# Graph layer with routed experts: adjacency turned by quarters of columns, and a reordered hand-over to the experts

**Trace summary.** How to read it: one execution, slowest core, us unless ns; L and a number is a source line. 1 busy time by engine, 2 the same in 40 slices (tenths; PEclk the granted TensorE clock), 3 DMA queues, 4 the chain that set the end, 5 groups by cost and what they waited for, 6 DMA issues and landing times.

```text
span 261.6 us, 4580 instructions
## 1 busy us (share of the span) xinstructions
PE 210.0 (80%) x1547; PEld 177.2 (68%) x1547; DVE 193.5 (74%) x639; ACT 45.6 (17%) x96; POOL 154.7 (59%) x300
## 2 busy tenths in 40 slices
PE   1385963899999999999997875547875999999970
PEld 0364752688888878787886664435763899999970
DVE  0389999258999999999998675457776077777783
ACT  1133652000001010100101000000024724444400
POOL 8799999257898788797896311111320344444431
PEclk9999899599999999999999999988997799999996
DMA  7999999999999999999999999996000001111111
GB/s 170 249 219 210 209 203 210 209 209 210 210 209 209 210 208 209 210 208 210 209 210 208 210 236 235 270 258 122 0 0 0 3 16 47 43 40 43 41 46 54
DMA packets 27591, 41.01 MB, mean 157 GB/s; under 512 B 2720, under 2 KB 10544, under 8 KB 27568
## 3 DMA queue, kind: packets, MB, share of 16 engines
q0 software_dynamic: 18432, 33.56, 68.8%
q1 hardware_dynamic: 7776, 5.98, 8.2%
q10 hardware_dynamic: 1360, 1.18, 1.8%
HBM read 72.17 MB, written 2.10 MB: 284 GB/s over the span
## 4 chain that ended last, share of the span: by engine, by line
PE 36%; DVE 31%; DMA 21%; issue 6%; POOL 1%; DVEq 1%; ACTq 1%; POOLq 0%; ACT 0%
PE bank L631 16%; DMA adj<-in_adj_dram 16%; DVE adj_t L414 14%; PE bank L692 10%; DMA x_res<-in_x_dram 6%; PE bank L680 3%; DVE y_parts L422 3%; PE bank L681 3%; PE bank L682 3%; DVE x_res L424 3%; DVE x_res L437 2%; DVE x_res L442 1%; DVE bn L377 1%; DVE xn_lo L463 1%; DVE xs L458 1%
## 5 line engine op out<-in xcount | busy, mean ns | idle before, releaser
L631 PE MATMUL bank<-y_parts,adj_t 128*128 128x257 f16 x1024 | 124.0, 280 | 21.5 <-DVE adj_t L414 16.9
L631 PEld LDWEIGHTS bank<-y_parts,adj_t 128*128 128x128 f16 x1024 | 100.7, 100 | 42.5 <-DVE adj_t L414 21.6
L414 DVE STREAM_TRANSPOSE adj_t<-adj 128x512 uint32<-128x512 uint32 x128 | 82.8, 685 | 15.3 <-DMA adj<-in_adj_dram 15.3
L297 POOL DMA_DIRECT2D adj<-in_adj_dram x128 | 70.9, 566 | 1.0 <-issue 0.5
L335 POOL TENSOR_TENSOR var<-mv,eps_const 128x1 f32<-128x1 f32 x32 | 6.1, 191 | 55.3 <-DVE mv L453 55.3
L692 PEld LDWEIGHTS bank<-adj,adj_t 128*128 128x128 f32 x256 | 30.6, 192 | 1.1
L692 PE MATMUL bank<-adj,adj_t 128*128 128x128 f32 x256 | 30.7, 275 | 0.0
L247 ACT ACTIVATE xn_hi<-bank 128x512 fp32r<-128x512 f32 x7 | 4.2, 598 | 142.9 <-PE bank L640 142.9
L279 ACT ACTIVATE adj_t<-bank,b_sel 128x512 f32<-128x512 f32 x32 | 22.0, 689 | 27.0 <-PE bank L682 27.0
L613 PE MATMUL bank<-wg,xs 128*128 128x256 f32 x64 | 18.7, 443 | 7.9 <-DVE x_res L424 4.7
L613 PEld LDWEIGHTS bank<-wg,xs 128*128 128x128 f32 x64 | 13.4, 221 | 11.4 <-issue 5.4
(11 more groups left out here) (95 smaller groups left out, 207.7 us busy)
## 6 DMA issues: line engine op xcount, KB each, us to landing
adj<-in_adj_dram POOLq DMA_DIRECT2D x128, 256.0 KB, 19.3
out_dram<-adj SPq DMA_DIRECT2D x32, 64.0 KB
x_res<-in_x_dram SPq DMA_DIRECT2D x4, 256.0 KB, 6.1
x_res<-in_x_dram ACTq DMA_DIRECT2D x4, 256.0 KB, 10.2
adj<-in_L_ffn_W_dram SPq DMA_DIRECT2D x1, 1024.0 KB, 17.6
adj<-in_L_ffn_b_dram SPq DMA_DIRECT2D x1, 512.0 KB, 22.6
wg<-in_L_gnn_weight_dram ACTq DMA_DIRECT2D x1, 128.0 KB, 3.9
bg_all<-in_L_gnn_bias_dram SPq DMA_DIRECT2D x1, 64.0 KB, 11.6
```

The lines of the kernel that those rows point to most:

```text
L297: pool.dma_start(adj_16[s][L * q:L * q + L, :, :], adj_v[i // 2, i % 2, q]).then_inc(adj_in[s][q], 16)
L414: dve.transpose(adj_t[i % 4][:, :, m * L:m * L + L, :].rearrange("p b r e -> p b (r e)").bitcast(U32), adj_16[i % SLOTS][:, m, :].bitcast( ...
L631: mm = pe.matmul(p_agg[i % 4], adj_t[i % 4][:, t // 2, :, t % 2], y_parts[:, t, :], start=(t == 0), stop=(t == T - 1))
```

**Starting point.**

| what | value |
|---|---|
| median of three runs | 262.53 us (261.2 to 265.19) |
| the profiled execution's own time, and its span | 263.39 us, 261.6 us |
| TensorE busy | 210.0 us, 80% |
| VectorE busy | 193.5 us, 74% |
| GpSimd busy | 154.7 us, 59% |
| ScalarE busy | 45.6 us, 17% |
| adjacency transfers (queue q0) | 33.56 MB written, 68.8% of 16 engines' span |
| products of the blocks (line 631) | 1024, 124.0 us busy |
| turns (line 414) | 128, 82.8 us busy, 685 ns each |
| mean granted clock of TensorE | 0.952 |

**Computes.**

```python
# x: 4096 x 128 f32, adj: 4096 x 4096 int32 (0 or 1)
def gnn(x, adj, weight, bias):
    a = adj.astype(x.dtype)
    x1 = a @ x / a.sum(axis=1, keepdims=True)
    return concatenate([x1, x], axis=1) @ weight + bias

def ffn(x, Wr, br, W1, b1, W2, b2, gamma, beta):   # one sequence, 8 experts, F = 256
    routing = softmax(mean(x over tokens) @ Wr + br)
    routing = softmax(routing * scale)        # scale: min(1, capacity / expected load)
    top_w, top_i = top_k(routing, 2)          # the same two experts for every token
    out = sum over k of softmax(top_w)[k] * (gelu(x @ W1[top_i[k]] + b1) @ W2[top_i[k]] + b2)
    return layer_norm(out + x) * gamma + beta

x = x + gnn(layer_norm(x), adj, ...)
x = x + ffn(layer_norm(x), ...)
```

**Change tried.** A turn now takes a quarter of the columns from all four parts of a block, in place of one part with all columns, so that one turn completes what eight products need; the products wait for their own quarter. The last block's transfers are made in two halves of columns with semaphores of their own, eight transfers in place of four, and its turns wait half by half. On VectorE, the router's sum over the first seven groups stands ahead of the last block's normalisation. The copy of the bias b1 goes behind the low part of W1, and in the first group of the expert stage the products with the low part of W1 come after the four with its high part. The products that nobody reads ahead of the experts grow from 22 to 42.

```diff
--- before.py
+++ after.py
@@ -35,7 +35,7 @@
     LAST = T - 1
     SLOTS = 8
     DW = 2 * D + 1
-    FILL, WARM = 6, 22
+    FILL, WARM = 6, 42
 
     with ExitStack() as ctx:
         def sb(name, shape, dt=F32):
@@ -123,6 +123,7 @@
         x_in = [sem(f"x_in{h}") for h in range(2)]
         wg_in = sem("wg_in")
         weights_in = sem("weights_in")
+        last_in = [sem(f"last_in{k}") for k in range(Q)]
         consts_set = sem("consts_set")
         late_in = sem("late_in")
         adj_in = [[sem(f"adj_in{s}_{k}") for k in range(Q)] for s in range(SLOTS)]
@@ -293,6 +294,13 @@
                 s = i % SLOTS
                 if i >= SLOTS:
                     pool.wait_ge(turned, 4 * (i - SLOTS) + 4)
+                if i == LAST:
+                    for half, landed in ((0, adj_in[s]), (1, last_in)):
+                        cols = slice(half * QS // 2, (half + 1) * QS // 2)
+                        for q in (0, 2, 1, 3):
+                            pool.dma_start(adj_16[s][L * q:L * q + L, :, cols], adj_v[i // 2, i % 2, q][:, :, cols])\
+                                .then_inc(landed[q], 16)
+                    return
                 for q in (0, 2, 1, 3):
                     pool.dma_start(adj_16[s][L * q:L * q + L, :, :], adj_v[i // 2, i % 2, q]).then_inc(adj_in[s][q], 16)
 
@@ -405,15 +413,19 @@
                     dve.wait_ge(x_in[1], 16 * Q)
                 stats1(g)
 
-            def turn(i, m):
-                if m == 0:
+            def turn(i, k):
+                if k == 0:
                     for q in range(Q):
                         dve.wait_ge(adj_in[i % SLOTS][q], 16 * (i // SLOTS + 1))
+                if k == 2 and i == LAST:
+                    for q in range(Q):
+                        dve.wait_ge(last_in[q], 16)
                 if i >= 4:
                     dve.wait_ge(agg_done, i - 3)
                 dve.transpose(
-                    adj_t[i % 4][:, :, m * L:m * L + L, :].rearrange("p b r e -> p b (r e)").bitcast(U32),
-                    adj_16[i % SLOTS][:, m, :].bitcast(U32)).then_inc(turned, 1)
+                    adj_t[i % 4][:, 4 * k:4 * k + 4, :, :].rearrange("p b r e -> p b (r e)").bitcast(U32)
+                    .rearrange("p b (m c) -> p m b c", m=Q),
+                    adj_16[i % SLOTS][:, :, k * QS // 4:(k + 1) * QS // 4].bitcast(U32)).then_inc(turned, 1)
 
             def own_and_low_y(g):
                 dve.wait_ge(rstd1_done, g + 1)
@@ -484,8 +496,6 @@
                 if i == 20:
                     dve.wait_ge(weights_in, 16 * 6)
                     dve.tensor_scalar(route[:, WR_MEAN, :], wr[:, :], float(P) / N, None, ALU.mult).then_inc(chain, 1)
-            normalise(LAST)
-
             links = [4]
 
             def link(ins):
@@ -500,6 +510,7 @@
             dve.wait_ge(xnt_copied, NF - 1)
             link(dve.reduce_sum(row(REST_SUM, 1), col_sum[:, 0:NF - 1], AX.X))
             link(dve.tensor_scalar(row(WR_REST), row(WR_MEAN), row(REST_SUM, 1), None, ALU.mult))
+            normalise(LAST)
             dve.wait_ge(col_summed, 1)
             dve.scalar_tensor_tensor(row(WR_SUMS), row(WR_MEAN), p_col, row(WR_REST), ALU.mult, ALU.add).then_inc(wr_scaled, 1)
             low_part(NF - 2)
@@ -530,10 +541,10 @@
             for k in range(TOPK):
                 chosen.append(dve.value_load(top_idx[0:1, k:k + 1], min_val=0, max_val=E - 1))
                 dve.tensor_copy(w1_hi[:, k * F:k * F + F], w1_all[:, bass.ds(chosen[k] * F, F)]).then_inc(w1_ready, 1)
-                dve.tensor_copy(b1_sel[:, k, :], b1_all[:, bass.ds(chosen[k] * NC, NC)]).then_inc(b1_ready, 1)
                 dve.wait_ge(w1_ready, 2 * k + 1)
                 dve.tensor_tensor(w1_lo[:, k * F:k * F + F], w1_all[:, bass.ds(chosen[k] * F, F)],
                                   w1_hi[:, k * F:k * F + F].bitcast(F32), ALU.subtract).then_inc(w1_ready, 1)
+                dve.tensor_copy(b1_sel[:, k, :], b1_all[:, bass.ds(chosen[k] * NC, NC)]).then_inc(b1_ready, 1)
             dve.wait_ge(exp_done, 3)
             link(dve.reciprocal(row(INV_SUM, 1), row(SUM_3, 1)))
             link(dve.tensor_scalar(row(TOP_WEIGHTS, TOPK), row(EXP_3, TOPK), row(INV_SUM, 1), None, ALU.mult))
@@ -624,10 +635,11 @@
                     turn_x(g + 2)
 
             def aggregate(i):
-                pe.wait_ge(turned, 4 * i + 4)
                 if i >= 4:
                     pe.wait_ge(x2_done, i - 3)
                 for t in range(T):
+                    if t % (T // 4) == 0:
+                        pe.wait_ge(turned, 4 * i + t // (T // 4) + 1)
                     mm = pe.matmul(p_agg[i % 4], adj_t[i % 4][:, t // 2, :, t % 2], y_parts[:, t, :],
                                    start=(t == 0), stop=(t == T - 1))
                 mm.then_inc(agg_done, 1)
@@ -647,7 +659,7 @@
 
             def keep_busy(products):
                 for i in range(products):
-                    pe.matmul(bank[0][:, 0:2 * P], y_parts[:, i, 0:P], y_parts[:, i, 0:2 * P], start=True, stop=True)
+                    pe.matmul(bank[0][:, 0:2 * P], y_parts[:, i % T, 0:P], y_parts[:, i % T, 0:2 * P], start=True, stop=True)
 
             pe.wait_ge(y_lo_done, T)
             pe.wait_ge(self_added, T)
@@ -670,17 +682,24 @@
             keep_busy(WARM)
 
             def hidden(f, j):
+                cols = slice(f * FW, (f + 1) * FW)
                 pe.wait_ge(xn_lo_done, f + 1)
+                if f == 0:
+                    pe.wait_ge(w1_ready, 2 * j + 1)
                 for k in range(j * NC, j * NC + NC):
-                    if f == 0 and k % NC == 0:
-                        pe.wait_ge(w1_ready, 2 * j + 2)
+                    ks = slice(k * P, k * P + P)
                     if f >= 1:
                         pe.wait_ge(gelu_done, HC * f - HC + k + 1)
-                    ks, cols = slice(k * P, k * P + P), slice(f * FW, (f + 1) * FW)
                     pe.matmul(bank[k][:, :], w1_hi[:, ks], xn_hi[:, cols], start=True, stop=False)
                     pe.matmul(bank[k][:, :], w1_hi[:, ks], xn_lo[:, cols], start=False, stop=False)
-                    pe.matmul(bank[k][:, :], w1_lo[:, ks], xn_hi[:, cols], start=False, stop=True)\
-                        .then_inc(hid_mm_done, 1)
+                    if f >= 1:
+                        pe.matmul(bank[k][:, :], w1_lo[:, ks], xn_hi[:, cols], start=False, stop=True)\
+                            .then_inc(hid_mm_done, 1)
+                if f == 0:
+                    pe.wait_ge(w1_ready, 2 * j + 2)
+                    for k in range(j * NC, j * NC + NC):
+                        pe.matmul(bank[k][:, :], w1_lo[:, k * P:k * P + P], xn_hi[:, cols], start=False, stop=True)\
+                            .then_inc(hid_mm_done, 1)
 
             def combine(f, h):
                 s = f % 2
```

**After the run.** The changed kernel takes 259.10 us (median of 20 runs, 256.94 to 261.37) where the kernel before takes 262.51 (20 runs, 260.08 to 267.0): 3.4 us less. The time lies in the predicted range, and within 2% of the time before, to which the prediction gave 0.33. The gain is 1.1% where 2.4% was forecast. The profiled execution took 258.54 us, its span is 256.7 us.

A forecast was written before the change was run, and what follows sets the result against it. It took adjacency transfers to bound the kernel up to about 182.6 us, then one serial chain to the first expert product, then TensorE. Terms 3.2 + 0.2 + 0.45 + 2.3, about 6.2 us, gave 256.3 us, range 253.0 to 260.3.

The forecast's parts named there:

- That the transfers bound the first part, and quarters can't shorten it: Up to about 182.6 us adjacency transfers bound the kernel; quarters don't make them faster, only the chain behind the last landing counts.
- 3.2 us for the last block: Last adjacency block: turns and products overlap its second half's transfer, products end near 185.7 us; 3.2 of 4 us reach the router.
- The 0.8 us that the forecast took off for block 30's additions: Ahead of the router: block 30's additions fill VectorE, so of the 4 us gained about 3.2 reach the router.
- 0.2 us from summing ahead of the last norm: Router on VectorE: summing ahead of the last block's normalisation gives 0.2 us.
- 0.45 us from W1's low part last: First expert products: those on W1's high part no longer wait for the low part (0.43 us), so start 0.45 us earlier.
- 3 us at three chances in four (2.3 in the sum) from full clock at the experts: First two expert groups: 42 fillers (5.0 us) replace 3.1 us idle, giving full clock; 3 us saved, three chances in four.
- The sum: Whole kernel: the terms 3.2 + 0.2 + 0.45 + 2.3 give about 6.2 us saved, 256.3 us.
- The strongest way to slower: Last blocks and fillers at half clock: fillers end 9 us after their start, experts held up 3.5 us, 264 us; slower 0.05.

**Why the prediction was half wrong.**

Main cause of the measured outcome: turning by quarters of columns lets TensorE work on the last block while VectorE still turns it. Together with the last block's transfers in halves this brings the last norm (the last block's normalisation), and so the router, 1.8 us forward. With the old turns and the whole last transfers put back, and the rest of the change kept, the kernel took 260.94 us against 259.10 for the whole change. The 20 more products that nobody reads (fillers) gave nothing.

Distances read from the timelines of nine traces, in us. Each is the difference of two start times, and each column begins where the one before it ends. Blocks 30 and 31 are the last two of the adjacency:

| kernel | block 30's first turn at | from there to the last norm | from there to the first expert product | from there to the first product with W2 |
|---|---|---|---|---|
| before | 178.05 | 14.25 | 7.31 | 8.42 |
| changed | 178.23 | 12.43 | 7.55 | 5.55 |
| changed, second trace | 177.61 | 12.43 | 7.50 | 5.57 |
| changed, 22 fillers | 178.08 | 12.44 | 7.94 | 5.57 |
| changed, 22 fillers, second trace | 180.52 | 12.43 | 7.22 | 5.54 |
| changed, last transfers whole | 178.20 | 12.89 | 6.67 | 5.55 |
| changed, low part of group six earlier | 180.56 | 11.86 | 8.93 | 5.55 |
| changed, old turns, 42 fillers | 178.09 | 14.49 | 7.64 | 5.55 |
| changed, old turns, 22 fillers | 177.95 | 14.57 | 6.69 | 5.54 |

**That the transfers bound the first part, and quarters can't shorten it: right.** Block 30's first turn comes at 178.05 us before and 178.23 after, both ended by a landing.

**3.2 us for the last block: the mechanism right, the size wrong.** The forecast was that two turns and 16 products would be done while the second half was still on its way, so that the products end near 185.7 us. They ended near 187.2 (they began at 183.49 and took 3.75 us), since the first of them could not start early: VectorE has 4.42 us of work from block 30's first turn to block 31's first turn, and block 31's turn then waits for no transfer. With the last transfers left whole the last norm came only 0.46 us later. Taking 0.66 us of VectorE's work (the low part of the sixth group of tokens) out of that stretch brought the last block's first turn 0.58 us and the last norm 0.57 us forward. So this term measured 1.82 us (14.25 against 12.43; 2.06 and 2.14 against the two kernels with the old turns), of which the halves are 0.46. The 0.8 us that the forecast took off for block 30's additions came: the last division starts at 188.03, 0.79 us after the products end. The forecast allowed for a backlog of VectorE behind the last block, but not for the one ahead of it.

**0.2 us from summing ahead of the last norm: nearly right.** From the last norm to the copy of W1's high part the kernel before took 6.41 us, and the three changed kernels whose clock was near full when the router's product ran took 6.23 to 6.25 (last transfers whole; old turns with 42 and with 22 fillers). A part is paid ahead of the norm: from block 31's first turn to that copy it is 15.91 us before and 15.79 and 15.80 with the old turns, which leaves 0.1 us. In the changed kernel's own trace that product fell into the slow clock (0.60 us in place of 0.39), and its 6.41 us show no gain.

**0.45 us from W1's low part last: right in size, but the fillers took it away.** From the copy of the high part to the first expert product it was 0.90 us before. It is 0.44 us in the three traces with 22 fillers, and in the one where the 42 ran at full clock (with the last transfers whole; there they took 4.84 us, close to the 5.0 forecast). Where the clock fell while the 42 ran, the experts waited for them: 1.14 us in the changed kernel, 1.08 in its second trace, 1.41 with the old turns, 1.57 with VectorE's low part earlier.

**3 us at three chances in four (2.3 in the sum) from full clock at the experts: the step that failed.** The forecast was that 42 fillers, where 22 had left TensorE idle for 3.1 us, would keep the clock up until the experts. The full clock is there in every trace of a changed kernel, and the distance is the one forecast: 5.55 us in place of 8.42. But the same 5.54 to 5.57 us stand in the three traces with 22 fillers. So the 20 more are not what gives it, and the times agree: 258.55 us with 22 against 259.15 with 42, and 261.08 against 260.94 with the old turns. The forecast took one trace, in which the clock fell at the first expert product, for the rule. In eight of the nine traces the clock falls for some 3 to 7 us somewhere around the router: at the last small sums for the router, at the start of the fillers, or, in that one trace, at the experts. In the ninth (last transfers whole) it fell earlier, during block 30's products. Nor is the fall free when it misses the experts. Where the small sums ran in it, the last norm to the copy of W1's high part took 6.78, 7.36 and 7.50 us in place of 6.23, and in the second of these runs late fillers came on top. From the last norm to the first product with W2 the changed kernels took between 12.2 us and 14.5.

Whether the kernel before usually loses the 2.87 us (8.42 against 5.55) is argued, not shown, since only one execution of it has a trace here. The old turns with 22 fillers differ from the kernel before only in the two reorderings; if the kernel before lost the 2.87 us in most runs, and this one did not, its ratio would be near 0.987 (2.87 and 0.65 us of 262.5), and it is 0.9973, at least 0.9926. By the medians it is 1.8 us faster than the kernel before (261.08 against 262.91), more than the reorderings give and less than 3.5. Both fit a loss in some runs only.

The place of the fall differs between two traces of one kernel: with 22 fillers it came about 11.8 us after block 30's first turn in one (a mean of 0.93 in 189 to 190 us and 0.50 in the next) and about 12.5 us in the other (1.00 up to 193 us, 0.54 in the next). The Trainium skill, "TensorE: Matmul & The Clock Gate", Part 1, "What's actually happening", says that the window by which the chip judges TensorE's activity is free-running and is not reset when a kernel starts. It says that the point of the transition at a kernel's start therefore varies. The two traces with 22 fillers agree with such a variation, while in the two traces of the whole change the fall came at nearly the same place, 13.5 and 13.4 us after that turn.

**The sum.** From block 30's first turn to the first expert product it is 21.56 us before and 19.98 and 19.93 in the two traces of the changed kernel: 1.6 us, since the slow clock took back what the sums and W1 had given. A part that the forecast didn't have comes at the very end. A drain that GpSimd runs when its work is done lasts 5.15 us in the four traces with whole last transfers and 3.68 in the five with halves, and VectorE's last two instructions start 4.6 us before the end of the span in those four and 4.0 to 4.1 in these five. So the halves are worth nearly 0.6 us more there; why the drain is shorter was not tested. That makes 2.2 us, and measured are 3.4 us by the medians, and 3.0 us (2.2 to 3.8) by the ratio. The rest, about 1 us, may be the runs in which the kernel before loses time to the clock at the experts; this is not shown. The 4.9 us between the two profiled spans is no measure: 2.87 us of it is the one trace's slow clock at the experts.

**The strongest way to slower** had the last blocks and the fillers at half clock, the fillers ending 9 us after their start, and 264 us. A part of it came: the fillers were at half clock for some 3 us and held up the first expert product by about 0.7 us (1.14 against 0.44). They took 6.17 us, since the clock came back while they ran.

**What to carry to other kernels.**

Before you price an earlier landing, add up what the engine that consumes it still has to do: here VectorE had 4.42 us of other work, so halves of the last transfer brought the router 0.46 us forward and finer hand-over to TensorE gave the rest of the 1.8. Don't price a slow clock from a single trace: see in a second one, or in the scatter of the times, whether it falls in the same place. Compare the ends of two traces as well: here 0.6 us of the gain lay behind the last computing instruction. Work that only keeps an engine busy stands in its queue: sized for the full clock, the 42 fillers delayed the real work by 0.6 to 1.1 us in the four traces in which the clock fell while they ran.

**What was not expected of the hardware.**

- The clock fell after short waits only, and stayed up after a longer idle time. In the changed kernel it fell near 191.7 us, after waits of 0.61 and 1.23 us; TensorE was busy for 0.70 us from 188 to 190 us and for 1.84 us from 190 to 192. In the second run with 22 fillers it was 1.00 up to 193 us in spite of 3.40 us idle ahead of block 30's products.
- The landing of block 30 varied between executions, from 177.61 to 180.56 us in the nine traces, whatever the change: nearly as much as the whole gain.
- GpSimd's closing drain took 5.15 us in each of the four traces with four transfers for the last block, and 3.68 us in each of the five with eight.
